# A two-layer attention and convolution kernel: the scale chains of both group norms and all low halves of y move to GpSimd, in a new order of work, with a new set-up, per-head weights and an end that is written out

## The chip, the core and the metric

The kernel runs on one core of a Trainium2 chip. A core has five engines that run on their own and wait for one another through semaphores: TensorE (PE, matrix products; its weight loads are shown as PEld), VectorE (DVE), ScalarE (ACT), GpSimd (POOL) and SyncE (SP), which here only issues DMAs. The metric is the device time of one execution in microseconds; the kernel before was run three times.

## The reference

x is 32 samples of 128 channels and 64x64 pixels, in f32. Two layers follow each other, both of the form x = x + layer(group_norm(x)), with 32 groups of 4 channels:

```python
def layer0(x, g, w_qkv, mem_kv, w_out, b_out):       # linear attention, 4 heads of 32
    xn = x / max(norm(x, axis=1), 1e-12) * g * C ** 0.5
    q, k, v = split(einsum('bchw,oc->bohw', xn, w_qkv), 3)      # (b, heads, 32, 4096)
    k, v = concat(mem_k, k), concat(mem_v, v)                   # 4 memory columns ahead
    q = softmax(q, axis=-2) * 32 ** -0.5                        # over a head's channels
    k = softmax(k, axis=-1)                                     # over the pixels
    out = (k @ v^T)^T @ q                                       # per head
    return einsum('bchw,oc->bohw', out, w_out) + b_out

def layer1(x, w3, w1, b):    # where (j - i) % 4 == 0 a 3x3 convolution, elsewhere 1x1
    return conv3x3(x, w3 * m3) + einsum('oi,bihw->bohw', w1 * ~m3, x) + b.sum(axis=1)

x = x + layer0(group_norm(x))
x = x + layer1(group_norm(x))
```

## The kernel before

Channels are the 128 partitions, in an order in which the channels with the same remainder by 4 stand together (4 residues of 32). A sample's 4096 pixels are the columns, cut in four units of 1024 (v = 0 to 3) or eight chunks of 512 (j = 0 to 7). Precise products are made in f16 with high and low halves: `high_u`, `high_k`, `high_q`, `high_y` (ScalarE) round to f16, and `low_u`, `low_k`, `low_q`, `low_y` subtract to get the rest, three products for one.

A sample goes through these stages. `load` (SyncE) brings it in two halves. `x_stats`, `x_moments` (VectorE) make means and squares, `group_means` (TensorE) averages over a group, and a chain of ten one-column steps, `seed` and `scale_shift` (VectorE), gives the scale; `group_norm_x` (GpSimd) applies it. `square`, `norm_sums`, `norm_log`, `norm_power`, `norm_parts` make 1/norm of each pixel, `inv_norm` spreads it to all channels and `normalise` multiplies. `rough_k` and `rough_q` are coarse drafts of keys and queries that only serve for maxima (`max_k`, `shift_k`, `row_k`, `max_q`, `rows_q`). `keys`, `exp_keys`, `context` make the context from u and its turned copies (`turn_u`, a transposing DMA); `queries`, `exp_queries`, `denominators`, `den_log`, `den_power`, `den_parts`, `den_broadcast`, `soften` make the queries. `weigh_context`, `turn_context`, `keep_turned`, `value_context`, `mask_context`, `mix_weights`, `split_mix` turn the context into one 128x128 matrix with the value and output weights in it, and `mix` and `residual` give y, the first layer's output. `square_y`, `y_moments`, `group_means` and a chain of twelve steps (`y_seed`, `y_scale`, the same `seed` and `scale_shift`) give the second norm's scale; `group_norm_y`, `high_y`, `low_y` apply it. `conv_dense` makes the central tap and the 1x1 part of a chunk in three products; `conv_ring` makes the other eight taps in 32 products of 96 rows, out of REP, a tile with copies of HI and LO that `replicate_high` and `replicate_low` (SyncE's DMAs) fill. `finish` adds the result to the image, and `store` writes it out. `low_y` is made by VectorE for units 0 and 2 and by GpSimd for 1 and 3.

Nothing schedules this at run time. Each engine runs a list of calls written out by hand, one `step(p, a, c, e)` for each of batch + 3 passes: in a pass, sample p is normed, a (the one before) goes through the attention, c (two before) is convolved up to chunk 4, and e (three before) gets its chunks 5 to 7. Every engine takes its instructions strictly in that order. TensorE's results lie in eight banks: three pairs of two (pair 2 is the convolution's, and the keys' and queries' in between) and two single ones. A product that reuses a bank waits for the engine that empties it.

## Time and profile before

| | us |
|---|---|
| three runs: median (lowest, highest) | 2020.36 (2018.03, 2023.75) |
| the profiled execution, its own time | 2011.88 |
| its span | 2010.1 |
| busy in it: TensorE, VectorE, ScalarE, GpSimd | 1882.8, 1676.3, 1361.0, 1321.8 |
| the load of half an image, issue to landing (median) | 4.8 |

The span goes from the first to the last instruction. An engine's busy time leaves out its waits and its bookkeeping. The profile's mean granted TensorE clock is 0.983 of full speed.

### The profile page before, as it was taken

To read this page: it belongs to the slowest core of one execution; us is meant where nothing else is said; L and a number is where in the kernel's file an instruction comes from. 1 tells how busy PE (TensorE), PEld (TensorE's weight loads), DVE (VectorE), ACT (ScalarE), POOL (GpSimd) and SP (SyncE) were. 2 spreads that over 40 slices of the span, in tenths; PEclk is the share of its full clock that TensorE was granted. 3 is DMA by queue.
4 is the path that set the end of the run, shared out by engine and by line. 5 is a ranking of instruction groups with operands and counts; after the bars stand their busy time and mean duration, and the time that the engine had idled before them with its cause. 6 is when DMAs were issued, how large, how long until landed. Compare 5 with 4: busy or idle time off the path is not lost.

```text
span 2010.1 us, 50737 instructions
## 1 busy us (share of the span) xinstructions
PE 1882.8 (94%) x21199; PEld 1017.6 (51%) x21199; DVE 1676.3 (83%) x3144; ACT 1361.0 (68%) x1476; POOL 1321.8 (66%) x737
## 2 busy tenths in 40 slices
PE   2889999999999999999999999999999999999995
PEld 0445545555544555554555554455554455555452
DVE  5688888888888888888888888888888888888862
ACT  2667668767667776766876766777766777676660
POOL 5566667776667676666776665777666767666652
PEclk9789999999999999999999999999999999999997
DMA  5358778787877797876878777778787778787665
GB/s 108 64 96 176 162 159 162 160 177 160 165 162 160 156 183 154 174 163 159 161 161 170 165 163 156 154 167 177 152 175 154 162 155 180 148 174 162 130 132 129
DMA packets 349427, 312.96 MB, mean 156 GB/s; under 512 B 299152, under 2 KB 299920, under 8 KB 341008
## 3 DMA queue, kind: packets, MB, share of 16 engines
q1 hardware_dynamic: 347712, 308.73, 73.8%
q8 instruction: 168, 2.75, 0.6%
q10 hardware_dynamic: 1168, 0.98, 0.2%
q14 instruction: 59, 0.48, 0.1%
q0 software_dynamic: 320, 0.01, 0.0%
HBM read 68.10 MB, written 67.11 MB: 67 GB/s over the span
## 4 chain that ended last, share of the span: by engine, by line
PE 66%; DVE 17%; SPq 9%; DMA 4%; issue 2%; ACT 1%; POOL 0%; ACTq 0%
PE pair_ps L813 21%; PE pair_ps L795 8%; PE pair_ps L756 6%; PE pair_ps L804 4%; PE bank_ps L710 4%; DVE u L1121 4%; DVE km L1124 3%; PE pair_ps L776 3%; SPq L320 2%; DVE yg_lo L1171 2%; SPq L333 2%; DVE image L1176 2%; DVE bn L1045 2%; PE bank_ps L786 2%; PE pair_ps L741 2%; PE bank_ps L765 2%
## 5 line engine op out<-in xcount | busy, mean ns | idle before, releaser
L813 PE MATMUL pair_ps<-replicas,w_rep 96*32 96x512 f16 x8192 | 490.5, 384 | 11.7 <-DMA replicas<-yg_lo 11.3
L441 POOL TENSOR_TENSOR u_lo<-u,u_hi 128x1024 f16<-128x1024 f32 x128 | 270.3, 2144 | 274.3 <-ACT u_hi L558 274.3
L444 POOL TENSOR_TENSOR exp_kT_lo<-exp_kT,exp_kT_hi 128x1024 f16<-128x1024 f32 x128 | 273.6, 2137 | 206.4 <-ACT exp_kT_hi L567 203.4
L813 PEld LDWEIGHTS pair_ps<-replicas,w_rep 96*32 96x32 f16 x8192 | 204.4, 96 | 260.1 <-issue 85.2
L447 POOL TENSOR_TENSOR u_lo<-exp_q,u_hi 128x1024 f16<-128x1024 f32 x128 | 272.6, 2141 | 45.5 <-ACT u_hi L573 44.7
L558 ACT ACTIVATE u_hi<-u 128x1024 f16<-128x1024 f32 x128 | 134.9, 1054 | 134.8 <-DVE u L1121 130.1
L1176 DVE SCALAR_TENSOR_TENSOR image<-pair_ps,image 128x512 f32<-128x512 f32 x256 | 176.0, 688 | 55.0 <-PE pair_ps L813 49.4
L437 POOL TENSOR_SCALAR u<-image,st 128x1024 f32<-128x1024 f32 x128 | 179.6, 1411 | 40.4 <-DVE st L1075 40.4
L564 ACT ACTIVATE exp_kT<-pair_ps,zcol 128x1024 f32<-128x1024 f32 x128 | 142.0, 1109 | 90.3 <-PE pair_ps L756 87.7
L573 ACT ACTIVATE u_hi<-exp_q 128x1024 f16<-128x1024 f32 x128 | 133.9, 1046 | 97.1 <-DVE exp_q L1163 97.1
L454 POOL TENSOR_TENSOR yg_lo<-u,yg_hi 128x1024 f16<-128x1024 f32 x64 | 152.9, 2390 | 68.5 <-ACT yg_hi L581 68.5
L1167 DVE SCALAR_TENSOR_TENSOR image<-pair_ps,b,image 128x1024 f32<-128x1024 f32 x128 | 164.2, 1283 | 26.9 <-PE pair_ps L795 23.7
L756 PE MATMUL pair_ps<-wqk_hi,u_hi 128*128 128x128 f16 x1024 | 181.5, 222 | 0.0
L765 PE MATMUL bank_ps<-uT_hi,exp_kT_hi 128*128 128x129 f16 x1024 | 180.0, 220 | 0.3 <-POOL exp_kT_lo L444 0.3
L756 PE MATMUL pair_ps<-wqk_lo,u_hi 128*128 128x128 f16 x1024 | 180.1, 220 | 0.0
L756 PE MATMUL pair_ps<-wqk_hi,u_lo 128*128 128x128 f16 x1024 | 180.1, 220 | 0.0
L768 PE MATMUL bank_ps<-uT_hi,exp_kT_lo 128*128 128x129 f16 x1024 | 179.7, 220 | 0.0
L767 PE MATMUL bank_ps<-uT_lo,exp_kT_hi 128*128 128x128 f16 x1024 | 179.5, 219 | 0.0
L1163 DVE TENSOR_TENSOR exp_q<-exp_q,pair_ps 128x1024 f32<-128x1024 f32 x128 | 152.7, 1214 | 31.1 <-PE pair_ps L717 31.1
L581 ACT ACTIVATE yg_hi<-image,st 128x1024 f16<-128x1024 f32 x128 | 158.0, 1237 | 16.0 <-DVE st L1080 12.3
L570 ACT ACTIVATE exp_q<-pair_ps,zcol 128x1024 f32<-128x1024 f32 x128 | 142.2, 1111 | 37.1 <-PE pair_ps L779 37.1
L450 POOL TENSOR_SCALAR u<-image,st 128x1024 f32<-128x1024 f32 x128 | 154.8, 1228 | 18.2 <-DVE st L1080 18.2
(179 smaller groups left out, 4601.2 us busy)
## 6 DMA issues: line engine op xcount, KB each, us to landing
image<-in_x SPq DMA_DIRECT2D x256, 256.0 KB, 4.8
out<-image SPq DMA_DIRECT2D x512, 128.0 KB, 2.3
replicas<-yg_hi SPq DMA_DIRECT2D x256, 165.0 KB, 3.6
replicas<-yg_hi SPq DMA_DIRECT2D x256, 107.2 KB, 2.3
replicas<-yg_lo SPq DMA_DIRECT2D x128, 165.0 KB, 4.1
replicas<-yg_lo SPq DMA_DIRECT2D x128, 107.2 KB, 2.3
uT_hi<-u_hi SPq DMA_TRANSPOSE x128, 4.4
uT_lo<-u_lo SPq DMA_TRANSPOSE x128, 4.2
```

What stands on the lines that cost most here:

```text
L437: pool.tensor_scalar(px(U, v), px(image(s), v), st[:, 0, 9:10], st[:, 0, 10:11], ALU.mult, ALU.add).then_inc(xg_ready, 1)
L441: pool.tensor_tensor(px(UL, v), px(U, v), px(UH, v), ALU.subtract).then_inc(ul_ready, 1)
L444: pool.tensor_tensor(KL[:, v % 2], KT[:, v % 2], KH[:, v % 2], ALU.subtract).then_inc(kl_ready, 1)
L447: pool.tensor_tensor(px(EL, v), px(EQ, v), px(EH, v), ALU.subtract).then_inc(el_ready, 1)
L756: mm = pe.matmul(bank[:, b * P:(b + 1) * P], u[:, c0:c0 + P], w[:, 1], start=False, stop=(b == 3 and n == 2), skip_group_check=True)
L765: pe.matmul(ps[:, 0:P + 1], hi, UTH[:, block, 0:P + 1], start=(v == 0 and b == 0), stop=False, skip_group_check=True)
L767: pe.matmul(ps[:, 0:P], hi, UTL[:, block], start=False, stop=False, skip_group_check=True)
L768: mm = pe.matmul(ps[:, 0:P + 1], lo, UTH[:, block, 0:P + 1], start=False, stop=(v == UNITS - 1 and b == UB - 1), skip_group_check=True)
L795: mm = pe.matmul(ps[:, (j % 2) * BANK:(j % 2 + 1) * BANK], w[:], e[:, j * BANK:(j + 1) * BANK], start=(n == 0), stop=(n == 2))
L813: mm = pe.matmul(conv_ps[32 * r:32 * r + 32, j % 2], w_rep[0:32 * SLOTS, tap, r], rep[:, j * ROWS + dy:(j + 1) * ROWS + dy, dx:dx + SIDE], ...
L1167: dve.scalar_tensor_tensor(out=unit, in0=ps[:], scalar=b01[:], in1=unit, op0=ALU.add, op1=ALU.add, accum_out=y_sums[:, v:v + 1]).then_inc( ...
L1176: dve.scalar_tensor_tensor(out=chunk, in0=conv_ps[:, j % 2], scalar=1.0 / W_SCALE, in1=chunk, op0=ALU.mult, op1=ALU.add).then_inc(out_read ...
```

## The change

GpSimd makes `seed` (without its copy) and `scale_shift` of both norms, and all four `low_y` of a sample; VectorE keeps the copy of the group means. The pass is cut at another place: a pass now runs from the third query draft of a to the second of p, so chunks 5 to 7 of c are in the same pass as the others, and e is only stored. The y chain of a sample starts at the end of the pass in which y is made. The last sample's convolution is a function of its own, `drain`, in which VectorE does `group_norm_y` and `low_y`, and SyncE and ScalarE share the copies. The value and output weights are multiplied once, per head, in the set-up (`fold_values`), so `value_context` and `mask_context` go and `mix_weights` becomes eight products of 32 rows. ScalarE does the reordering of the weights. The loops now run over batch + 1 passes. The core of the diff:

```diff
-            for s in range(batch + 3):
+            for s in range(batch + 1):
                 step(known(s), known(s - 1), known(s - 2), known(s - 3))
+            drain(batch - 1, batch - 2)
...
@@ SyncE
+            load(0, 0)
+            load(0, 1)
+            for h in range(2):
+                sp.wait_ge(x_in[h][0], at_load(0))
+            load(1, 0)
+            load(1, 1)
...
@@ GpSimd, in a pass
+                if c is not None:
+                    pool.wait_ge(y_stat, at(c, Y_STEPS, 5))
+                    y_scale(c)
+                    pool.wait_ge(y_stat, at(c, Y_STEPS, Y_STEPS))
+                    group_norm_y(c, 0)
+                if a is not None:
                     pool.wait_ge(uh_ready, at(a, UNITS, 4))
                     low_u(a, 3)
+                if c is not None:
+                    pool.wait_ge(yg_ready, at(c, UNITS, 1))
+                    pool.wait_ge(hi_ready, at(c, UNITS, 1))
+                    low_y(c, 0)
+                    group_norm_y(c, 1)
...
+                if p is not None and not first(p):
+                    pool.wait_ge(x_stat, at(p, X_STEPS, 4))
+                    x_scale(p)
...
@@ ScalarE, start of a pass
+                if c is not None:
+                    act.wait_ge(y_stat, at(c, Y_STEPS, Y_STEPS))
+                    high_y(c, 0)
+                if a is not None:
                     act.wait_ge(k_max, at(a, 8, 7))
                     exp_memory()
+                if c is not None:
+                    high_y(c, 1)
+                if a is not None:
                     act.wait_ge(kT_done, at(a, UNITS, 1))
-                    exp_keys(a, 0, pair_ps[2])
+                    exp_keys(a, 0, pair_ps[1])
...
@@ ScalarE, set-up
+            act.activation(perm_qkv, raw_qkv.rearrange("p t (i r) -> p t r i", r=RES), ACT.Copy).then_inc(setup_act, 1)
+            act.activation(perm_w1, raw_w1.rearrange("p (i r) -> p r i", r=RES), ACT.Copy).then_inc(setup_act, 1)
+            act.activation(perm_w3, raw_w3.rearrange("p (i r t) -> p t r i", r=RES, t=TAPS), ACT.Copy).then_inc(setup_act, 1)
...
@@ TensorE
             def mix_weights(ps):
-                pe.matmul(ps[:, 0:P], ctxT_sb[:], woT[:], start=True, stop=True).then_inc(mix_pe, 1)
+
+                for h in range(HEADS):
+                    q = slice(DH * h, DH * h + DH)
+                    pe.matmul(ps[q, 0:P], AT_sb[:, q], value_out[:, h], start=True, stop=False)
+                for h in range(HEADS):
+                    q = slice(DH * h, DH * h + DH)
+                    mm = pe.matmul(ps[q, 0:P], pkT_sb[:, q], memory_out[:, h], start=False, stop=True)
+                mm.then_inc(mix_pe, 1)
...
@@ TensorE, start and end of a pass
                 if a is not None:
+                    pe.wait_ge(kT_exp, at(a, UNITS, 1))
+                    rough_q(a, 2, pair_ps[1])
                     pe.wait_ge(q_max, at(a, 5, 1))
...
                     keys(a, 1, pair_ps[0])
...
+                    pe.wait_ge(q_max, at(a, 5, 2))
+                    rough_q(a, 3, pair_ps[2])
...
+                if p is not None:
+                    pe.wait_ge(k_max, at(p, 8, 3))
+                    rough_q(p, 0, pair_ps[0])
+                    pe.wait_ge(k_max, at(p, 8, 7))
+                    turn_k_max(bank_ps[1])
+                    pe.wait_ge(ul_ready, at(p, UNITS, 1))
+                    pe.wait_ge(k_max, at(p, 8, 8))
+                    keys(p, 0, pair_ps[1])
+                    if c is not None:
+                        pe.wait_ge(out_ready, at(c, CHUNKS, 8))
+                    rough_q(p, 1, pair_ps[2])
...
@@ VectorE
             def weigh_context(s, ps):
...
+                did(dve.tensor_tensor(z[:, 0:1], ps[:, P:P + 1], pk_sum[:], ALU.add), wait=False)
+                did(dve.tensor_copy(A_sb[:], ps[:, 0:P]))
+                did(dve.reciprocal(z[:, 1:2], z[:, 0:1]), wait=False)
...
             def split_mix(s, ps):
...
+                did(dve.tensor_scalar(MT_h[:], ps[:, 0:P], z[:, 1:2], None, ALU.mult))
...
@@ VectorE, the last sample
+            def drain(c, e):
+                dve.wait_ge(y_stat, at(c, Y_STEPS, Y_STEPS))
+                group_norm_y(c, 0)
+                dve.wait_ge(yg_ready, at(c, UNITS, 1))
+                dve.wait_ge(hi_ready, at(c, UNITS, 1))
+                last_low_y(c, 0)
+                group_norm_y(c, 1)
...
```

On GpSimd, in the middle of the program, a pass before reads like this (`u_lo<-u` is `low_u`, `exp_kT_lo` is `low_k`, `u<-image` is a group norm, L450 of y and L437 of x, `yg_lo` is `low_y`, `u_lo<-exp_q` is `low_q`):

```order
L441 TENSOR_TENSOR u_lo<-u,u_hi 128x1024 x4
L444 TENSOR_TENSOR exp_kT_lo<-exp_kT,exp_kT_hi 128x1024 x2
L450 TENSOR_SCALAR u<-image1,st 128x1024 x4
L444 TENSOR_TENSOR exp_kT_lo<-exp_kT,exp_kT_hi 128x1024
L454 TENSOR_TENSOR yg_lo<-u,yg_hi 128x16x64
L444 TENSOR_TENSOR exp_kT_lo<-exp_kT,exp_kT_hi 128x1024
L437 TENSOR_SCALAR u<-image0,st 128x1024 x2
L454 TENSOR_TENSOR yg_lo<-u,yg_hi 128x16x64
L437 TENSOR_SCALAR u<-image0,st 128x1024 x2
L447 TENSOR_TENSOR u_lo<-exp_q,u_hi 128x1024 x4
```

In the changed kernel the part from the last steps of the y chain (`st`) to the last `low_k` is:

```order
L512 TENSOR_SCALAR st<-st 128x1
L516 TENSOR_SCALAR st<-b1s,st 128x1
L517 TENSOR_SCALAR st<-st 128x1
L544 TENSOR_SCALAR u<-image0,st 128x1024
L535 TENSOR_TENSOR u_lo<-u,u_hi 128x1024
L548 TENSOR_TENSOR yg_lo<-u,yg_hi 128x16x64
L544 TENSOR_SCALAR u<-image0,st 128x1024
L538 TENSOR_TENSOR exp_kT_lo<-exp_kT,exp_kT_hi 128x1024 x2
L544 TENSOR_SCALAR u<-image0,st 128x1024
L548 TENSOR_TENSOR yg_lo<-u,yg_hi 128x16x64
L544 TENSOR_SCALAR u<-image0,st 128x1024
L538 TENSOR_TENSOR exp_kT_lo<-exp_kT,exp_kT_hi 128x1024
```

The y chain now stands between the third and the fourth `low_u`, and the y norm moved ahead of the key halves. Two more `low_y`, the last `low_k` and the ten steps of the x chain follow before the four `group_norm_x`.

On TensorE, around the first keys, before (L813 ring, L733 `rough_k`, L804 dense, L741 `rough_q`, L822 the turn of the key maximum, L749 and what follows `keys`):

```order
L733 MATMUL pair_ps<-u_hi,wqk_hi 128x512 x2
L804 MATMUL pair_ps<-yg_hi,w_mid 128x512 x2
L804 MATMUL pair_ps<-yg_lo,w_mid 128x512
L733 MATMUL pair_ps<-u_hi,wqk_hi 128x512 x2
L813 MATMUL pair_ps<-replicas,w_rep 32x512 x32
L741 MATMUL pair_ps<-wqk_hi,u_hi 128x128 x8
L822 MATMUL bank_ps<-ident_bf,kneg_bf 33x128
L741 MATMUL pair_ps<-wqk_hi,u_hi 128x128 x8
L749 MATMUL pair_ps<-krow,ones_bf 128x512 x2
```

and in the changed kernel (L982 ring, L898, L971, L906, L991 and L914 in the same roles):

```order
L898 MATMUL pair_ps<-u_hi,wqk_hi 128x512 x2
L971 MATMUL pair_ps<-yg_hi,w_mid 128x512 x2
L971 MATMUL pair_ps<-yg_lo,w_mid 128x512
L898 MATMUL pair_ps<-u_hi,wqk_hi 128x512 x4
L982 MATMUL pair_ps<-replicas,w_rep 32x512 x32
L906 MATMUL pair_ps<-wqk_hi,u_hi 128x128 x8
L991 MATMUL bank_ps<-ident_bf,kneg_bf 33x128
L914 MATMUL pair_ps<-krow,ones_bf 128x512 x2
```

The second draft left its place between the turn and the keys and stands behind the first keys, in the convolution's pair. On VectorE the rows of that stretch were (L1133 the row of the key maximum, L1137 the query maxima, L1092 to L1096 `y_moments`):

```order
L1176 SCALAR_TENSOR_TENSOR image2<-pair2_ps,image2 128x512
L1133 COPY krow<-bank1_ps 33x512
L1137 TENSOR_REDUCE qm<-pair1_ps 128x32
L1137 TENSOR_REDUCE qm<-pair0_ps 128x32
L1092 TENSOR_REDUCE st<-y_sums 128x1
L1093 TENSOR_REDUCE st<-y_squares 128x1
```

and are now:

```order
L1319 COPY krow<-bank1_ps 33x512
L1323 TENSOR_REDUCE qm<-pair0_ps 128x32
L1358 SCALAR_TENSOR_TENSOR image2<-pair2_ps,image2 128x512 x2
L1323 TENSOR_REDUCE qm<-pair2_ps 128x32
L1323 TENSOR_REDUCE qm<-pair1_ps 128x32
L1247 BN_STATS bn<-image2 128x6 x2
L1323 TENSOR_REDUCE qm<-pair2_ps 128x32
```

The finishes of the last two chunks (L1358) stand between the first and the second query maximum (L1323), and the first statistics of the next image (L1247) between the third and the fourth. On SyncE a pass had the load of the next image's first half ahead of everything else:

```order
L302 DMA image1<-in_x 32x2048 x4
L332 DMA_TRANSPOSE uT_hi<-u_hi 128x8x128
L333 DMA_TRANSPOSE uT_lo<-u_lo 128x8x128
L308 DMA out<-image1 32x1024 x8
L332 DMA_TRANSPOSE uT_hi<-u_hi 128x8x128
L333 DMA_TRANSPOSE uT_lo<-u_lo 128x8x128
L302 DMA image1<-in_x 32x2048 x4
```

It now has it behind the stores of units 0, 1 and 2 and the turned copies of the first two units:

```order
L312 DMA out<-image1 32x1024 x8
L333 DMA_TRANSPOSE uT_hi<-u_hi 128x8x128
L334 DMA_TRANSPOSE uT_lo<-u_lo 128x8x128
L312 DMA out<-image1 32x1024 x4
L333 DMA_TRANSPOSE uT_hi<-u_hi 128x8x128
L334 DMA_TRANSPOSE uT_lo<-u_lo 128x8x128
L306 DMA image1<-in_x 32x2048 x4
```

The wait of this load for the stores of the same buffer stands with it.

## Rows read from the trace of the kernel before

**Rows 1.** Table of stretches, the middle: from, to, length, each engine's busy time (instructions), clock, DMA
```profile
168.40:1897.30 1728.90, 1682.40 (x19200) 914.67 (x19198) 1502.46 (x2786) 1230.24 (x1334) 1176.24 (x638) 1.00 0.78 163
```

**Rows 2.** TensorE's waits in that stretch: waiting <- waited for, total, times, longest
```profile
PE pair_ps L717 <- DVE u L1121: 16.0, 29, 0.6
PE bank_ps L819 <- DVE st L1054: 15.0, 13, 1.2
```

**Rows 3.** Timeline of the start: start us, length us, engine, line, instruction [idle before]
```profile
20.80 4.62 POOL L457 TENSOR_SCALAR_AFFINE_SELECT minus_max<-minus_max 128x4096 bf16<-128x4096 bf16 x1
...
32.02 4.93 POOL L437 TENSOR_SCALAR u<-image,st 128x1024 f32<-128x1024 f32 x4 [6.59 <-DVE st L1075]
...
35.10 2.19 ACT L543 ACTIVATE exp_kT<-u,zcol 128x1024 f32<-128x1024 f32 x2
...
47.64 0.61 PE L717 MATMUL pair_ps<-parts,spread 32*128 32x512 bf16 x4 [6.08 <-DVE parts L1111]
```

**Rows 4.** Timeline of the end
```profile
1960.61 1.93 PE L813 MATMUL pair_ps<-replicas,w_rep 96*32 96x512 f16 x32
...
1964.38 0.27 DVE L1060 TENSOR_SCALAR st<-st 128x1 f32<-128x1 f32 x1
...
1967.49 4.64 ACT L581 ACTIVATE yg_hi<-image,st 128x1024 f16<-128x1024 f32 x4 [12.08 <-DVE st L1080]
...
1968.87 2.15 DVE L1171 TENSOR_TENSOR yg_lo<-u,yg_hi 128x1024 f16<-128x1024 f32 x1 [1.41 <-POOL u L450]
...
1980.63 5.66 PE L813 MATMUL pair_ps<-replicas,w_rep 96*32 96x512 f16 x64 [6.82 <-DMA replicas<-yg_lo]
```

**Rows 5.** Timeline of the start, GpSimd's small instructions
```profile
0.24 0.10 POOL L1401 MEMSET const-float32-0.0<- 128x1 f32 x1 [0.24 <-issue]
...
8.02 2.92 POOL L422 TENSOR_SCALAR_AFFINE_SELECT same_group<-same_group 128x128 f32<-128x128 f32 x7
```

**Rows 6.** Groups by line, GpSimd, the middle stretch: operation xcount | busy us, mean ns | idle before
```profile
L441 POOL TENSOR_TENSOR u_lo<-u,u_hi 128x1024 f16<-128x1024 f32 x116 | 245.1, 2145 | 244.8 <-ACT u_hi L558 244.8
L437 POOL TENSOR_SCALAR u<-image,st 128x1024 f32<-128x1024 f32 x116 | 164.0, 1422 | 32.8 <-DVE st L1075 32.8
L454 POOL TENSOR_TENSOR yg_lo<-u,yg_hi 128x1024 f16<-128x1024 f32 x58 | 138.3, 2384 | 62.5 <-ACT yg_hi L581 62.5
L450 POOL TENSOR_SCALAR u<-image,st 128x1024 f32<-128x1024 f32 x116 | 137.6, 1206 | 0.0
```

**Rows 7.** Groups by line, the whole span
```profile
L564 ACT ACTIVATE exp_kT<-pair_ps,zcol 128x1024 f32<-128x1024 f32 x128 | 142.0, 1109 | 90.3 <-PE pair_ps L756 87.7 <-POOL exp_kT_lo L444 1.1
L710 PE MATMUL bank_ps<-exp_kT,red_norm 128*32 128x512 f32 x512 | 94.4, 621 | 4.0 <-ACT exp_kT L543 3.9
L836 PE MATMUL bank_ps<-woT,ctxT_sb 128*128 128x128 f32 x64 | 15.9, 332 | 0.0
```

**Rows 8.** Timeline of one sample in the middle, first broadcast, then drafts and keys
```profile
1056.75 0.39 PE L717 MATMUL pair_ps<-parts,spread 32*128 32x512 bf16 x2
...
1068.37 0.62 PE L741 MATMUL pair_ps<-wqk_hi,u_hi 128*128 128x128 f16 x8
...
1068.49 0.69 DVE L1176 SCALAR_TENSOR_TENSOR image<-pair_ps,image 128x512 f32<-128x512 f32 x1
...
1068.92 0.23 PE L822 MATMUL bank_ps<-ident_bf,kneg_bf 128*33 128x128 bf16 x1
...
1069.09 0.62 PE L741 MATMUL pair_ps<-wqk_hi,u_hi 128*128 128x128 f16 x8
1069.19 0.42 DVE L1133 COPY krow<-bank_ps 33x512 bf16<-33x512 bf16 x1
1069.53 1.21 DVE L1137 TENSOR_REDUCE qm<-pair_ps 128x32 bf16<-128x1024 f32 x1
...
1069.76 0.39 PE L749 MATMUL pair_ps<-krow,ones_bf 1*128 1x512 bf16 x2
```

**Rows 9.** DMA issues: out<-in, queue, kind, count, KB each, median us to landing
```profile
image<-in_x SPq DMA_DIRECT2D x256, 256.0 KB, 4.8
```

894 lines of the change are left out of this document (506 added, 388 removed).

## The prediction

> **What bounds the kernel now.** I read the table of stretches first, then TensorE's waits, then the timeline at the places that the change touches. The reader is to see three things.
>
> First, the middle is a TensorE kernel. From the first rescaling (L1121) of the third sample to that of the last, 29 samples take 1728.9 us, 59.6 each, and TensorE is busy for 1682.4 of them, 58.0 a sample [rows 1]. Only 1.6 us a sample can be won without taking work off TensorE. VectorE has 51.8 us of work in a sample and GpSimd 40.6 [rows 1].
>
> Second, two thirds of that idle time have two places [rows 2]: the fourth broadcast waits for VectorE to empty its bank (16.0 us in all), and the mean product of the first norm waits for VectorE's statistics (15.0).
>
> Third, the two ends are long. At the start the first norm is applied only at 32.02 us, and the first broadcast is at 47.64 [rows 3]. At the end TensorE finishes the convolution of the last sample but one at 1962.5 (1960.61 + 1.93) and starts the ring of the last at 1980.63, 18.1 us later [rows 4].
>
> **The change, part by part.**
>
> *Start.* Today GpSimd has its constants at 25.4 us (20.80 + 4.62) and waits until 32.02 for the scale, since VectorE reorders the weights ahead of the chain; and ScalarE takes the first norm row only at 35.10, after the set-up [rows 3]. Changed: the reordering goes to ScalarE, the chain to GpSimd behind its constants, two memsets leave GpSimd, and the second image is loaded only when the first is in. Without the memset that ends at 20.80 and the smaller one the constants should be ready at about 21; ten chain steps (0.33 each, below) end at 24.3. The first unit is out at 25.5 (1.21 later), and ScalarE is free for it, 9.6 us earlier than 35.10. From 35.10 to 47.64 nothing on the path changes: the broadcast comes up to 9.6 us earlier. The rest of the set-up (taps, value products) lies in waits of that stretch, but some may show: I take 8.5, bounds 5 and 9.6.
>
> *First sample.* In the pass that follows, little overlaps. The new order puts the division row ahead of the context weights and drops a product step and a masking on the chain from the denominators to the mix. It adds a wait of the third query draft for the first key exponential (1.11 us [rows 7]) and the splitting of the convolution's weights behind the query maxima (some 3 us, partly under TensorE). I take 3 us gained, bounds 0 and 5.
>
> *Scale chains on GpSimd.* VectorE does the twelve steps of the y chain in 3.1 us, 1964.38 to 1967.49, 0.26 a step with its wait [rows 4]. GpSimd takes over 12 + 10 steps a sample. The trace has no such step there. From below: a memset of one column takes 0.10 [rows 5]; with the wait for the step before, 0.12 as between the selects, some 0.23. From above: seven dependent selects of 128x128 take 2.92, 0.42 each [rows 5], of which part is columns that a one-column step hasn't got; two scalars read from memory may eat that up. I take 0.33, in the middle; ends 0.23 and 0.45.
>
> *GpSimd's sum.* Twelve subtractions at 2.14, eight norms at 1.21, four low halves of y at 2.16: 25.7 + 9.7 + 8.6 = 44.0 us, and 22 x 0.33 = 7.3: 51.3 of 59.6 us, where there were 40.6. The norm of x is priced at the 1.21 of L450 and not at 1.42, the low half near a subtraction and not at 2.38 [rows 6]: the excess comes while VectorE makes its own low half, which takes 2.15 at 1968.87 beside GpSimd's norm [rows 4], and VectorE's part goes away.
>
> *Where the y chain ends.* Counted from a sample's first broadcast (time 0), by the new order with these durations: rescaled units at 1.65, 4.1, 5.75, 7.8; GpSimd's first three subtractions end at 4.95, 7.4, 9.55 (2.14 each, behind the high halves); the mean of y is copied at 9.15, so the chain runs from 9.6 to 13.6. Behind it ScalarE makes two high halves of y (1.16 each, four in 4.64 [rows 4]) and the memory exponential (0.4) before it may take the first key exponential, at 16.4; done 1.11 later, 17.5. TensorE's third query draft waits for that.
>
> *TensorE at the same place.* Today the first query draft starts 11.6 us after the first broadcast (1068.37 - 1056.75 [rows 8]). The new order puts one more ring (1.85) and a mean product (0.25) in between and takes the bank wait out (16.0/29 = 0.55): 13.2. The turn of the maximum follows 0.55 later, at 13.75 [rows 8]. Today a second draft then covers VectorE's copy of the row: keys follow the turn by 0.84 and TensorE stays busy. In the new order nothing stands between, so 0.84 less the turn's own 0.23 is idle: 0.6. The second draft now goes into the convolution's bank behind the keys, so it waits for a maximum (it starts 0.61 after the turn and takes 1.21) and two finishes at 0.69: 3.2 after the turn, where the keys end at 2.7: 0.5 idle. The third draft gets its turn at 17.6 and its bank at 17.5 to 17.6: just in time. With 0.3 for what such a walk leaves out, that is 1.4 us idle a sample, against 1.6 now, as the waits of [rows 2] have found other work in front: the fourth broadcast stands behind ring 5, the mean product at 36.9 with its statistics ready by 31.7.
>
> *TensorE's work.* The value products go: two of the kind of L836, 64 instructions in 15.9 us [rows 7], and a smaller one, six instructions and 1.1 to 1.5 us a sample. Eight small ones of 32 output rows come, 16 instructions. The nearest rows are the 32-row sums L710, 94.4/512 = 0.18 for four times the columns, and L836, 0.25 for the full width: 16 x 0.05 to 16 x 0.18 = 0.8 to 2.9. I take 1.1, near the low end since they too write 32 rows each. So no change in work: 58.0 + 1.4 = 59.4 us a sample, 0.2 less, 6 us over 30 samples.
>
> *Slack further on.* By the same walk the x chain runs from 37.8 (behind the last key subtraction) to 41.1, the norm and square of the first unit end at 43.5 where TensorE wants them at 44.1; the low halves of the queries end 1 to 2 us before their mixes. About 1 us of slack in all.
>
> *End.* The y chain of the last sample no longer waits for the last ring: its mean product stands behind ring 5, 4.4 us before the convolution's end (two rings of 1.93 and a dense step), and the chain ends about when the convolution does, not 5 us after it (1967.49). VectorE then makes norm and low half in turn, 0.8 + 2 x (1 + 1.3) = 5.5 us, and the copies, shared by two queues, need some 4.5 more: the ring can start about 10 us after the previous one, not 18.1. From there TensorE is bound as now. I take 8, bounds 5 and 11.
>
> *Sum.* Profiled execution 2011.9 (span 2010.1 + 1.8): - 8.5 - 3 - 6 - 8 = 1986.4. The runs' median, 2020.4, is 8.5 above the profiled execution; I carry that over: 1995 us.
>
> **Rivals.**
>
> *A: the chain on GpSimd is dear (slower).* Place: the wait of the third query draft for the key exponential, behind the y chain and two high halves. At 0.45 a step the y chain is 1.4 us longer, all of it idle TensorE, and the x chain 1.2 longer, just over the slack: 1.5 us a sample, 45 in all, and 2 at the ends: 2042. It decides from about 0.40 a step on: there 30 x 0.85 have used up the 25.5 us of the sum. For it: the walk has no room at that place. Against it: part of the select's 0.42 is columns.
> The Trainium skill, GPSIMD Engine Reference, section Performance versus the Vector engine, speaks against this change: elementwise work costs about twice VectorE's there, and "use DVE for elementwise" stays its rule. By that rule a step would be an estimated 0.51 and the time about 2085. The trace agrees for the low halves (2.38), and bears less of it out for the norms, 1024 columns in 1.21.
>
> *B: the middle gets shorter too.* At 0.25 a step and with the small products at 0.8 the period is 58.9: 15 us less, 1980. For it: VectorE loses some 9 of 51.8 us (22 steps of 0.26, two low halves) and holds little up. Against it: it needs two low prices, and walks leave waits out.
>
> *C: a late load.* Half an image is now loaded behind two turns of u in SyncE's queue, where today it stands first in the pass: issued at 13.3 to 15, landed 4.8 later [rows 9], at 19.9, where VectorE wants it at 19.7, between two query maxima. A queue that is 1 us late costs some 0.8 us a sample, 24 in all: 2019. For it: no room. Against it: the maximum behind it is due only 1.3 us later.
>
> **How the numbers follow.** The forecast (ends shorter, middle nearly level) 0.48, own range 1983 to 2010; A 0.22, B 0.18, C 0.12. A difference under 0.3% (6 us) can't be told from none here: 2014.3 to 2026.4 is no change. Faster: 0.44 of the forecast's, all of B, 0.03 of C: 0.65. Same: 0.03 + 0.03 (A) + 0.05 (C): 0.11. Slower: 0.24. The range goes from below B to A's price: 1974 to 2042.
>
> **What would show it.** Right: the first broadcast at 38 to 41 us; chain steps on GpSimd 0.28 to 0.38 from start to start; a period of 59.2 to 59.7 with TensorE's idle time in front of the keys and of the second draft; ring 0 of the last sample 9 to 12 us after the ring before. Wrong: steps over 0.40 and TensorE waiting for the key exponential (A), VectorE's statistics waiting for the image's DMA (C), a period under 59 (B).

## The result and the profile after

| | before | after |
|---|---|---|
| median, 18 runs each | 2021.92 us (2017.26 to 2026.94) | 2016.68 us (2013.28 to 2017.45) |
| ratio | | 0.9974, interval 0.9966 to 0.9982 |
| profiled execution | 2011.88 us | 2017.05 us |
| its span | 2010.1 us | 2015.3 us |
| VectorE, GpSimd busy in the middle, per sample | 51.8, 40.6 us [rows 1] | 42.7, 50.0 us |

The change makes the kernel 0.26% faster, less than the 0.3% below which the prediction would speak of no change. The forecast was 1.3%, 1995 us. Three things need an explanation: the ends, which got shorter about as forecast; the middle, which got longer; and that the profiled execution got slower by 5.2 us while the median fell by 5.2.

The row of the table of stretches for the middle, from VectorE's first rescaling of the third sample to that of the last (from and to, length, each engine's busy time with its instructions, clock, DMA share, GB/s):

```profile
160.99:1909.75 1748.76, 1674.29 (x19492) 896.18 (x19491) 1237.99 (x2060) 1233.41 (x1334) 1450.38 (x1334) 1.00 0.79 162
```

29 samples in 1748.76 us are 60.30 each, where before they took 59.62 [rows 1]. TensorE's work fell, from 58.01 to 57.73 us a sample; its idle time rose from 1.6 to 2.57. TensorE's waits in that stretch say where it is (waiting, waited for, total us, times, longest):

```profile
PE bank_ps L872 <- ACT exp_kT L642: 21.4, 29, 0.7
PE pair_ps L914 <- DVE krow L1319: 17.4, 29, 0.6
PE pair_ps L906 <- ACT exp_kT L672: 14.9, 29, 0.5
PE pair_ps L906 <- DVE image L1358: 11.6, 29, 0.4
PE pair_ps L898 <- DVE km L1309: 6.4, 29, 0.2
```

The first and the third are not in the forecast's walk: 0.74 us a sample of the first norm's sum waiting for ScalarE's square (L642), and 0.51 of the third query draft waiting for the first key exponential (L672). Both stand behind a scale chain on GpSimd. The second (0.60, keys behind the copy of the row) and the fourth (0.40, second draft behind its bank) are as forecast (0.6 and 0.5). The waits of [rows 2] are gone.

The start, from the timeline (start us, length us, engine, line, instruction, idle before). It answers to [rows 3]:

```profile
16.21 4.62 POOL L481 TENSOR_SCALAR_AFFINE_SELECT minus_max<-minus_max 128x4096 bf16<-128x4096 bf16 x1
...
24.78 4.74 POOL L531 TENSOR_SCALAR u<-image,st 128x1024 f32<-128x1024 f32 x4
26.01 2.34 ACT L642 ACTIVATE exp_kT<-u,zcol 128x1024 f32<-128x1024 f32 x2 [3.28 <-POOL u L531]
...
38.97 0.61 PE L881 MATMUL pair_ps<-parts,spread 32*128 32x512 bf16 x4 [4.07 <-DVE parts L1296]
```

GpSimd's constants are ready at 20.83, its first norm starts at 24.78 instead of 32.02, and the first broadcast comes at 38.97 instead of 47.64.

The end, answering to [rows 4]:

```profile
1972.89 0.38 POOL L497 TENSOR_SCALAR st<-st 128x1 f32<-128x1 f32 x1 [10.38 <-DVE st L1272]
...
1974.85 1.93 PE L982 MATMUL pair_ps<-replicas,w_rep 96*32 96x512 f16 x32
...
1977.39 2.38 ACT L689 ACTIVATE yg_hi<-image,st 128x1024 f16<-128x1024 f32 x2 [9.90 <-POOL st L517]
1978.74 1.23 DVE L1366 TENSOR_TENSOR yg_lo<-u,yg_hi 128x1024 f16<-128x1024 f32 x1 [0.44 <-ACT yg_hi L689]
...
1988.05 6.95 PE L982 MATMUL pair_ps<-replicas,w_rep 96*32 96x512 f16 x64 [6.13 <-DMA replicas<-yg_lo]
```

The last chain starts before the last ring of the sample ahead, and the next ring starts at 1988.05, 11.3 us after that ring's end (1974.85 + 1.93), where it was 18.1.

So the 5.2 us of the span are made up like this. From the first rescaling of each sample to that of the next: start 48.3 to 39.6 (-8.7), first pass 59.2 to 58.9 (-0.3), second pass 60.9 to 62.5 (+1.6), 29 middle samples 1728.8 to 1748.8 (+19.9), what follows the last rescaling 112.8 to 105.6 (-7.2). 26 of the 30.7 us between the forecast and the measured profiled execution lie in the middle, where 6 us less were forecast and 19.9 more were measured.

The y chain in the middle, with what stands behind it, in the changed kernel:

```profile
1074.57 0.36 POOL L497 TENSOR_SCALAR st<-st 128x1 f32<-128x1 f32 x1
...
1076.04 0.27 POOL L511 TENSOR_SCALAR st<-st 128x1 f32<-128x1 f32 x1
1076.40 0.34 POOL L510 TENSOR_SCALAR st<-st 128x1 f32<-128x1 f32 x1
...
1078.73 0.29 POOL L517 TENSOR_SCALAR st<-st 128x1 f32<-128x1 f32 x1
...
1079.05 1.25 ACT L689 ACTIVATE yg_hi<-image,st 128x1024 f16<-128x1024 f32 x1 [5.15 <-POOL st L517]
1080.48 1.23 ACT L689 ACTIVATE yg_hi<-image,st 128x1024 f16<-128x1024 f32 x1
1081.61 1.10 ACT L672 ACTIVATE exp_kT<-pair_ps,zcol 128x1024 f32<-128x1024 f32 x1
```

Twelve steps from 1074.57 to 1079.05, 4.48 us or 0.373 a step: 0.19 to 0.36 of work and some 0.09 between one step and the next that needs it. The x chain of the same pass, with VectorE's work beside it:

```profile
1102.69 0.38 POOL L497 TENSOR_SCALAR st<-st 128x1 f32<-128x1 f32 x1 [0.32 <-DVE st L1260]
...
1104.49 0.75 DVE L1296 SCALAR_TENSOR_TENSOR nrm<-part,cut,nrm 128x512 f32<-128x512 bf16 x1
1104.68 0.77 POOL L510 TENSOR_SCALAR st<-st 128x1 f32<-128x1 f32 x1
...
1105.76 0.75 DVE L1296 SCALAR_TENSOR_TENSOR parts<-part,cut,nrm 128x512 bf16<-128x512 bf16 x1
1105.95 0.78 POOL L510 TENSOR_SCALAR st<-st 128x1 f32<-128x1 f32 x1
...
1107.55 2.37 POOL L531 TENSOR_SCALAR u<-image,st 128x1024 f32<-128x1024 f32 x2
```

Ten steps take 4.86 us, 0.486 each. The product L510 takes 0.34 in the y chain and 0.77 twice here, each time beside VectorE's split of the reciprocal denominators (L1296; den and nrm are one buffer).

### The profile page after: what moved, and what is told of

It is laid out like the page before. It is cut to its first block, busy times and chain, and to the rows that moved or that the text cites. A ratio compares the mean times of both kernels' runs of the same rounds, so it can differ in the third digit from the quotient of the medians.

```text
span 2015.3 us, 51224 instructions
## 1 busy us (share of the span) xinstructions
PE 1875.9 (93%) x21521; PEld 999.6 (50%) x21521; DVE 1387.7 (69%) x2342; ACT 1369.7 (68%) x1480; POOL 1604.6 (80%) x1495
## 4 chain that ended last, share of the span: by engine, by line
PE 58%; POOL 22%; ACT 10%; DVE 6%; issue 4%; DMA 0%; ACTq 0%; POOLq 0%
PE pair_ps L982 10%; PE pair_ps L943 8%; PE pair_ps L921 7%; POOL u_lo L535 7%; PE pair_ps L962 6%; PE bank_ps L872 4%; ACT yg_hi L689 4%; PE pair_ps L971 4%; POOL st L510 4%; PE bank_ps L953 3%; POOL st L511 3%; PE pair_ps L946 3%; PE bank_ps L930 2%; PE bank_ps L933 2%; DVE image L1352 2%
## 5 line engine op out<-in xcount | busy, mean ns | idle before, releaser
L982 PE MATMUL pair_ps<-replicas,w_rep 96*32 96x512 f16 x8192 | 522.0, 384 | 6.1 <-DMA replicas<-yg_lo 6.1
L982 PEld LDWEIGHTS pair_ps<-replicas,w_rep 96*32 96x32 f16 x8192 | 209.4, 96 | 264.5 <-issue 89.9
L1247 DVE BATCH_NORM_STATS2 bn<-image 128x6 f32<-128x512 f32 x256 | 161.0, 681 | 200.9 <-DMA image<-in_x 200.5
L548 POOL TENSOR_TENSOR yg_lo<-u,yg_hi 128x1024 f16<-128x1024 f32 x124 | 254.0, 2060 | 0.0
L642 ACT ACTIVATE exp_kT<-u,zcol 128x1024 f32<-128x1024 f32 x128 | 146.2, 1142 | 154.7 <-POOL u L531 151.8
L1358 DVE SCALAR_TENSOR_TENSOR image<-pair_ps,image 128x512 f32<-128x512 f32 x256 | 172.4, 682 | 40.5 <-PE pair_ps L982 39.1
L1323 DVE TENSOR_REDUCE qm<-pair_ps 128x32 bf16<-128x1024 f32 x128 | 152.9, 1214 | 30.8 <-PE pair_ps L906 30.8
L675 ACT ACTIVATE exp_kT_hi<-exp_kT 128x1024 f16<-128x1024 f32 x128 | 135.4, 1057 | 44.9 <-PE bank_ps L933 42.8
L971 PE MATMUL pair_ps<-yg_hi,w_mid 128*128 128x512 f16 x512 | 156.8, 388 | 6.2 <-DVE yg_lo L1366 3.3
```

The costliest lines, as they stand in the source:

```text
L548: pool.tensor_tensor(inner(LO, v), rows(px(YG, v)), inner(HI, v), ALU.subtract).then_inc(lo_ready, 1)
L971: mm = pe.matmul(conv_ps[:, j % 2], w_mid[:, w], data[:, j * ROWS + 1:(j + 1) * ROWS + 1, 1:1 + SIDE], start=(n == 0), stop=False, skip_gr ...
L982: mm = pe.matmul(conv_ps[32 * r:32 * r + 32, j % 2], w_rep[0:32 * SLOTS, tap, r], rep[:, j * ROWS + dy:(j + 1) * ROWS + dy, dx:dx + SIDE], ...
```

## The experiments

*Theory 1.* The chains are dearer on GpSimd than 0.33 us a step, and at both places their length goes straight into TensorE's idle time. *Rival.* The loss of the middle is the new order's own (its cut, its banks, its waits for the key row), wherever the chains stand and however long they are. All periods below are from one rescaling to the same one of the next sample, mean of the middle samples of the profiled execution.

**Shorter chains.** Two Newton rounds instead of three, with a seed and terms fitted to two; one chain at a time:

```diff
-                for n, (old, new) in enumerate(((6, 7), (7, 6), (6, 9))):
+                two = slot in (1,)
+                terms = TWO_TERMS if two else RSQRT_TERMS
+                for n, (old, new) in enumerate(((6, 7), (7, 9)) if two else ((6, 7), (7, 6), (6, 9))):
```

(Slot 1 is y, slot 0 is x; the seed changes too.)

> The changed kernel with two Newton rounds in place of three in the y chain (10 steps on GpSimd instead of 12, with a seed and terms to match; the scale is then good to about 5e-6). Theory 1 (the price of the chain steps on GpSimd ends as TensorE's idle time): the y chain gets 0.8 us shorter (2 x 0.40), the third query draft's wait for the first key exponential, 0.51 us a sample, goes, the period falls from 60.30 to about 59.8 and the time by some 15 us. Theory 2 (the new order's own gaps make the period, the chain lies beside them): period 60.2 to 60.3, time within 4 us of the changed kernel's.

> The same in the x chain alone (8 steps instead of 10). Theory 1: the x chain gets about 1.0 us shorter, the wait of the first norm sum for the first square (0.74 us a sample, behind ring 1) goes, period 59.6, the time about 22 us shorter than the changed kernel's. Theory 2: no change of the period.

| | median us | ratio to before | period |
|---|---|---|---|
| changed kernel | 2016.68 | 0.9974 | 60.30 |
| y chain of 10 steps | 2005.97 | 0.9940 (0.9923 to 0.9956) | 59.98 |
| x chain of 8 steps | 1990.84 | 0.9868 (0.9846 to 0.9890) | 59.50 |

The last row stands for three executions (1989.50 to 1994.50). A fourth took 9247.54 us, for a reason that no trace shows, and is left out of the median.

TensorE's waits with the short x chain, 25 samples in 300 to 1800 us:

```profile
PE pair_ps L923 <- DVE krow L1328: 15.0, 25, 0.6
PE pair_ps L915 <- ACT exp_kT L681: 12.7, 25, 0.5
PE pair_ps L915 <- DVE image L1367: 10.0, 25, 0.4
PE pair_ps L907 <- DVE km L1318: 5.5, 25, 0.2
```

The wait for the first square is gone, the wait for the key exponential (here L681) is untouched. With the short y chain it is the other way round: the square's wait stays (18.5 us, 25 times), the exponential's falls from 0.5 to 0.2. Two steps of the y chain are worth 0.32 us a sample, two of the x chain 0.80. The y chain got some 0.8 shorter and gave back less than half of that, because ScalarE then waits for TensorE's own keys:

```profile
1076.07 1.11 ACT L681 ACTIVATE exp_kT<-pair_ps,zcol 128x1024 f32<-128x1024 f32 x1 [0.36 <-PE pair_ps L930]
```

So about 0.2 of the 0.51 us of the third draft's wait are there with the shorter chain too, and only 0.32 are the y chain's.

**The chains back on VectorE, in the new order**, one at a time. VectorE makes the x chain behind its copy of the group means, or the y chain behind its own:

```diff
                     x_seed(p, bank_ps[1])
+                    dve.wait_ge(x_stat, at(p, X_STEPS, 4))
+                    x_scale(p)
```

(The same call goes from GpSimd, whose norm now waits for its own last low half in its place.)

> The x chain is back on VectorE, between the copy of the means and the parts of the denominators; all else as changed. Theory 1: the chain takes 2.6 us and not 4.9, the first norm ends 2.2 us earlier and the wait of 0.74 goes, but the parts of the denominators start 1.2 us later than their input is there and the first broadcast waits some 0.6: period 60.1 to 60.3, GpSimd's idle time up by 2 us. If the parts' delay is hidden by other work: 59.6. Theory 2: 60.3 or more, as nothing is gained at all.

> The y chain is back on VectorE, right behind the copy of the means, between the first and the second key maximum; all else as changed. Theory 1: the chain takes 3.1 us and not 4.5 and the wait of 0.51 goes, but it stands in front of three key maxima that TensorE waits for: drafts and the turn of the maximum come 2.5 to 2.8 us later, period 62 to 63, 55 to 80 us slower. So VectorE is a worse home for it in this order, though its steps are cheaper. Theory 2: the same sign, it can't tell the two apart.

Measured: x chain back 2121.37 us, ratio 1.0507 (1.0484 to 1.0530), period 63.8; y chain back 2145.69 us, ratio 1.0626 (1.0596 to 1.0656), period 64.7. The first missed by far. VectorE's timeline there:

```profile
1029.42 0.16 DVE L1292 COPY st<-bank_ps 128x2 f32<-128x2 f32 x1 [3.78 <-PE bank_ps L985]
...
1031.97 0.21 DVE L1273 TENSOR_SCALAR st<-st 128x1 f32<-128x1 f32 x1
1032.10 0.42 DVE L1327 CAST part<-nrm 128x512 bf16<-128x512 f32 x1
1032.55 1.57 DVE L1328 SCALAR_TENSOR_TENSOR nrm<-part,cut,nrm 128x512 f32<-128x512 bf16 x1
1034.16 1.32 DVE L1327 CAST part<-nrm 128x512 bf16<-128x512 f32 x1
```

Copy and chain took 2.7 us (1029.42 to 1032.10), as expected. But GpSimd's four norms (from 1032.29) now run beside the two splits, whose cast goes from 0.42 to 1.32 and whose subtraction from 0.75 to 1.57; the first broadcast (L878) waits 3.1 us in each sample for these parts. In the y case TensorE waits for the key maxima on VectorE (`km`, 69.5 us over 24 samples, 2.9 each; 2.5 to 2.8 were expected).

These waits are not the whole loss. The granted TensorE clock fell as well, in some samples and not in others. Two samples of the run with the x chain back, one after the other (the third last number is the clock):

```profile
1439.64:1504.93 65.29, 60.36 (x676) 31.50 (x675) 47.34 (x82) 42.86 (x46) 47.45 (x36) 0.95 0.70 149
1504.93:1567.46 62.53, 57.60 (x676) 31.03 (x674) 47.34 (x81) 42.79 (x46) 47.41 (x36) 1.00 0.75 156
```

In the first, TensorE is busy for 0.17 of the 2.5 us from 1482.0 on, and the clock is 0.50 (1.2 of 2.4 GHz) from 1484.5 to 1489.0; in the second the same wait passes without it. Nine of the 29 samples keep the full clock and take 62.5 to 62.9, 2.2 or more over the changed kernel; the other 20 take 64.2 to 65.3. With the y chain back, the seven samples at full clock take 62.7, inside the expected 62 to 63, and the others 64.2 to 67.9. So the waits cost some 2.3 us a sample in either run, and the lower clock behind them 1.3 and 2.1 more.

The rival falls in one respect: in this order each chain is better off on GpSimd than at the place on VectorE that was tried.

**ScalarE's first key exponential ahead of the second high half of y.**

```diff
-                if c is not None:
-                    high_y(c, 1)
                 if a is not None:
                     act.wait_ge(kT_done, at(a, UNITS, 1))
                     exp_keys(a, 0, pair_ps[1])
+                if c is not None:
+                    high_y(c, 1)
+                if a is not None:
...
```

> The changed kernel with one exchange on ScalarE: the first key exponential ahead of the second high half of y, three Newton rounds kept. Theory 1 (the third query draft waits 0.51 us a sample for this exponential, which stands behind the y chain and two high halves): the wait goes, and the later high half is wanted only by the next ring: period 60.3 to 59.9 to 60.0, 10 us less, about 2006 us, ratio 0.994. Rival (the time only moves on to the x chain, which has the last word in the period): period 60.2 to 60.3, 2014 to 2017 us, ratio 0.997 to 0.999.

2007.00 us, ratio 0.9934 (0.9917 to 0.9951), period 60.02: theory 1. The wait for the exponential fell to 4.6 us in 25 samples; the one for the square stayed (19.1).

**All of it together.**

> The changed kernel with two Newton rounds instead of three in both scale chains (10 and 8 steps instead of 12 and 10; the seed and the terms are refitted, what is computed is the same to the kernel's precision) and with ScalarE's first key exponential taken ahead of the second high half of y. Theory 1 (the chains' length on GpSimd ends as idle time of TensorE, in series at two places of a sample): the gains of the two short chains add, 0.32 and 0.80 us a sample, and the exchange gives back what is left of the third draft's wait, 0.1 to 0.2: period 59.0 to 59.2, 34 us below the changed kernel, about 1980 us, ratio to the kernel before 0.978 to 0.983. Rival (the two places share their slack, and the wait for the key row, 0.6 a sample, and for the image are a floor): no more than the short x chain alone gave, period 59.5, 1992 us, ratio 0.987.

1979.74 us, ratio 0.9801 (0.9783 to 0.9820), period 59.20. Its waits in the same 25 samples:

```profile
PE pair_ps L924 <- DVE krow L1329: 15.0, 25, 0.6
PE pair_ps L916 <- DVE image L1368: 10.0, 25, 0.4
PE pair_ps L908 <- DVE km L1319: 5.5, 25, 0.2
PE pair_ps L916 <- ACT exp_kT L681: 4.6, 25, 0.2
```

The gains of the two short chains add (0.32 + 0.80 = 1.12; measured 1.10). The exchange adds nothing to them: it and the short y chain take away the same 0.3 us, and the 0.1 to 0.2 expected on top did not come. What is left of TensorE's idle time, 1.5 us a sample, is near the 1.4 that the forecast had for the changed kernel. This version is 2.0% faster than the kernel before and 1.8% faster than the changed one.

**The control: two Newton rounds in the kernel before.**

> The kernel before with two Newton rounds instead of three in both chains, on VectorE, nothing else: the control for the short chains. Theory 1 (chain length costs the changed kernel because a step on GpSimd is dear and its place has no room): here two steps of 0.26 fewer in each chain are worth at most 0.2 us a sample, 2014 to 2021 us, ratio 0.997 to 1.0. Rival (chain length is what bounds both kernels, wherever the chain stands): 0.5 to 1 us a sample, 1990 to 2005 us, ratio 0.985 to 0.992.

2013.17 us, ratio 0.9960 (0.9944 to 0.9975), 8.8 us. Theory 1 had at most 0.3%, the rival 0.8% or more: it is nearer to theory 1, and a little over its edge. So of the 2.0% above some 0.4 would have come without the change. The profiled execution of this control does not show the gain: its period is 59.66 where it was 59.62, and TensorE waits for the first norm's statistics more often than before (13 times, [rows 2]):

```profile
PE bank_ps L826 <- DVE st L1061: 20.4, 18, 1.1
```

Its waits for the copies of y's low halves grew too, from 2.9 to 10.6 us. Its samples with the wait shown mostly take 59.7 where they took 60.2 before, and most of those without it 58.7 to 58.9, as before. So the gain may lie in the samples with the wait, which the next experiment explains; that isn't shown.

**Each part of the change alone, in the old order.** Chains on GpSimd, each ahead of the norm that uses it:

```diff
+                    pool.wait_ge(y_stat, at(c, Y_STEPS, 5))
+                    y_scale(c)
                     pool.wait_ge(y_stat, at(c, Y_STEPS, Y_STEPS))
                     group_norm_y(c, 0)
...
+                    pool.wait_ge(x_stat, at(p, X_STEPS, 4))
+                    x_scale(p)
                     pool.wait_ge(x_stat, at(p, X_STEPS, X_STEPS))
```

> The kernel before in its old order, with one part of the change alone: both scale chains on GpSimd, each in front of the group norm that uses it; VectorE only copies the two sums. Theory 1 (a chain on GpSimd costs 0.37 to 0.49 us a step against 0.26, which is 1.3 us more for the y chain and 2.2 for the x chain, in any order that has no more room): 0.5 to 1.5 us a sample more, 2036 to 2065 us, ratio 1.007 to 1.022. Rival (the old order has the room, the loss of the middle is made by the new order): 2016 to 2026 us, ratio 0.998 to 1.003; it would be under 1 if VectorE's freed 6 us a sample were worth something.

The low halves of y, all four on GpSimd:

```diff
+                    pool.wait_ge(hi_ready, at(c, UNITS, 1))
+                    pool.wait_ge(yg_ready, at(c, UNITS, 1))
+                    low_y(c, 0)
                     pool.wait_ge(hi_ready, at(c, UNITS, 2))
                     pool.wait_ge(yg_ready, at(c, UNITS, 2))
                     low_y(c, 1)
```

> The kernel before with one other part of the change alone: all four low halves of y on GpSimd (the even ones right ahead of the odd ones), the chains stay on VectorE. Theory 1 (in the kernel before the low half on VectorE and the one on GpSimd run at the same time in every sample, and slow one of them: in 13 of 29 samples of its profiled execution VectorE's takes 3.89 us instead of 1.87, its statistics come 2.0 later, and the period is 60.23 instead of 58.9 to 59.4; that makes both its wait of 15 us and the 10 us between its runs): the periods become equal, the runs lie within 4 us of each other, and where GpSimd's 4.1 us more leave the rings alone the period is 58.9: 2005 us, ratio 0.992. Rival (GpSimd's queue has no room for two more low halves in the old order; key and query halves behind them come 2 to 4 us later): period 60.5 to 62, 2045 to 2090 us, ratio 1.012 to 1.034; equal periods here too.

Chains alone: 2191.45 us, ratio 1.0853 (1.0830 to 1.0877), period 65.4. Both theories missed: the loss is 5.8 us a sample, not 1. Its first two waits of TensorE, 300 to 1900 us:

```profile
PE bank_ps L814 <- POOL exp_kT_lo L489: 46.6, 48, 1.5
PE pair_ps L825 <- ACT exp_q L619: 27.9, 24, 1.2
```

There the context sums wait twice a sample for GpSimd's low halves of the keys, which stand in GpSimd's queue behind the y chain and the norms. The 12 steps of the y chain take 4.6 us there, near the 4.48 of the changed kernel, so the steps are not dearer: the place costs more. These two waits are some 3 of the 5.8 us. TensorE's busy time rose too, from 58.01 to 59.87 us a sample at full clock, and why is open.

Low halves alone: 2071.34 us, ratio 1.0237 (1.0219 to 1.0255), period 61.6. That is the rival's number. Its way is not shown: TensorE's longest waits are for VectorE's copy of the context (39.1 us in 24 samples) and its parts (19.1), those for GpSimd's low halves of the keys 3.5 in all.

Alone the two moves make a sample 5.8 and 2.0 us longer; both at once, in the new order and with the products folded, it is 0.7 longer. The order and the folded products pay for most of their price (no run tells the two apart), the ends (-8.7 and -7.2 us) for the rest.

The run with the low halves alone also bears on the 10 us between the profiled execution of before and its median. The kernel before has two kinds of samples, short and long ones. Its timeline in a short one and in a long one:

```profile
254.16 1.87 DVE L1171 TENSOR_TENSOR yg_lo<-u,yg_hi 128x1024 f16<-128x1024 f32 x1
254.90 3.05 POOL L454 TENSOR_TENSOR yg_lo<-u,yg_hi 128x1024 f16<-128x1024 f32 x1
...
256.36 0.27 DVE L1054 TENSOR_SCALAR st<-st 128x1 f32<-128x1 f32 x1
...
1863.87 3.89 DVE L1171 TENSOR_TENSOR yg_lo<-u,yg_hi 128x1024 f16<-128x1024 f32 x1
1864.61 2.07 POOL L454 TENSOR_TENSOR yg_lo<-u,yg_hi 128x1024 f16<-128x1024 f32 x1
...
1868.09 0.28 DVE L1054 TENSOR_SCALAR st<-st 128x1 f32<-128x1 f32 x1
```

The first low half of a sample on VectorE and the first on GpSimd always meet. Either GpSimd's takes 3.05 and VectorE's at most 1.87, or GpSimd's takes 2.07 and VectorE's 2.6 to 3.9. Then the statistics behind it come up to 2.0 us later, the mean product waits up to 1.2 ([rows 2], L819, 13 times), and the sample takes 60.2 or 60.3 instead of 58.9 to 59.5. In the profiled execution 13 of 29 samples were long. With no low half on VectorE every sample of the middle but one has the same length (61.56), and the four runs of that kernel lie within 2.9 us, where eleven of the kernel before, taken with it, spread over 10.9. That other executions of before have more long samples, some nine for 10 us, fits this, but it is not shown: their traces weren't taken.

**Is it VectorE that makes two steps of the x chain slow?** Two kernels answer. Each shortens the subtraction of one pair of splits (L1296 serves both pairs) to 64 of its 512 columns from the second sample on; it leaves out the other 448, which keep old values, so neither computes the reference. First the splits of the norm's row:

> The changed kernel with VectorE's subtraction in the two splits of the first norm's row over 64 of its 512 columns (from the second sample on the other columns of the split's rest keep old values). Theory 1 (the two GpSimd steps of the x chain that take 0.77 us instead of 0.34 do so because this VectorE operation, two inputs from SBUF, 0.75 us, runs beside them): they fall to 0.34 to 0.45, the chain from 4.86 to about 4.1, TensorE's wait for the first norm sum from 0.74 to 0.1, period 59.5 to 59.7, about 1995 us, ratio 0.986 to 0.990. Rival (a product of three small operands is a slow step on GpSimd in itself, or it is delayed by its place): steps stay at 0.77, the wait stays, period 60.1 to 60.3, 2008 to 2017 us.

2013.42 us, period 60.30 and steps of 0.77 as before. As it turned out, these splits aren't beside the chain, so the run says nothing on either theory; it shows that a shorter split of the norm's row is worth nothing in the middle. Then the splits of the softmax denominators' reciprocal, which are beside the chain:

```diff
-                split_part(den, parts if n else den, n, chain(den_dve, s, 4, 2 * n), n == 1)
+                did, rest = chain(den_dve, s, 4, 2 * n), parts if n else den
+                w = slice(0, BANK if first(s) else 64)
+                did(dve.tensor_copy(part[:], den[:]))
+                did(dve.scalar_tensor_tensor(out=rest[:, w], in0=part[:, w], scalar=cut[:, n:n + 1],
+                                             in1=den[:, w], op0=ALU.mult, op1=ALU.add), wait=n != 1)
```

> The changed kernel with VectorE's subtraction in the two splits of the softmax denominators' reciprocal over 64 of its 512 columns (from the second sample on the other columns keep old values). The run with small splits of the norm's row missed its aim: the splits beside the x chain are these. Theory 1 (the two GpSimd steps of 0.77 us are so long because this VectorE operation, two inputs from SBUF, 0.75 us, runs beside them): they fall to 0.34 to 0.45, the chain from 4.86 to about 4.1, TensorE's wait for the first norm sum from 0.74 to 0.1, period 59.5 to 59.7, 1993 to 2000 us. Rival (a product of three small operands at this place is slow in itself): steps stay at 0.77, the wait stays, period 60.1 to 60.3, 2008 to 2017 us.

```profile
1094.66 0.28 DVE L1306 SCALAR_TENSOR_TENSOR nrm<-part,cut,nrm 128x64 f32<-128x64 bf16 x1
...
1094.85 0.60 POOL L510 TENSOR_SCALAR st<-st 128x1 f32<-128x1 f32 x1
...
1095.95 0.34 POOL L510 TENSOR_SCALAR st<-st 128x1 f32<-128x1 f32 x1
...
1097.12 1.19 POOL L531 TENSOR_SCALAR u<-image,st 128x1024 f32<-128x1024 f32 x1
```

One step fell to 0.34, the other, which still meets a cast and the shortened subtraction, to 0.60; the chain is 4.25 us long (1092.87 to 1097.12) instead of 4.86, TensorE's wait for the square falls from 0.74 to 0.14, the period is 59.71 and the time 1998.60 us, ratio 0.9903 (0.9873 to 0.9934). Theory 1 holds: chain, wait and period all got shorter by 0.6 us, so this meeting alone costs 0.59 us a sample, 18 us in all. That these splits are ready earlier is not what helps: no wait for them is among the waits of the changed kernel in the middle.

**One more exchange**, finishes of the convolution ahead of the first query maximum:

```diff
                     row_k(p, bank_ps[1])
-                    max_q(p, 0, pair_ps[0])
                 if c is not None:
...
                     finish(c, 7)
+                if p is not None:
+                    max_q(p, 0, pair_ps[0])
```

> The kernel with both short chains and the key exponential ahead, and on VectorE the last two finishes of the convolution ahead of the first query maximum. Theory 1 (0.4 us a sample of the idle time of TensorE that is left is the second query draft waiting for its bank, behind this maximum and the two finishes): the bank is free 1.2 us earlier, the wait goes, the maximum 1.3 later still ends ahead of the third draft: period 59.2 to 58.8 to 59.0, 1968 to 1974 us, ratio 0.973 to 0.976. Rival (the third draft takes over the wait): period 59.2 to 59.4, 1979 to 1986 us, ratio 0.980 to 0.983.

1979.93 us, ratio 0.9814 (0.9787 to 0.9841), period 59.19 where it was 59.20: the second draft's wait for its bank (10.0 us) is gone, and the third draft's for the exponential went from 4.6 to 19.0. The rival holds; 0.2 + 0.4 is one slack seen from two sides.

## Why the prediction was wrong

Taken in the order of its steps, in the profiled execution: it had 1986.4, measured were 2017.05.

- *Start*, 8.5 us forecast: 8.7. Right, and for its reason (GpSimd's constants at 20.8, chain at 0.38 a step, norm at 24.78).
- *First sample*, "I take 3 us gained, bounds 0 and 5": 0.3, and 1.6 lost in the pass behind it, which the sum did not have. In the first pass TensorE waits 3.0 us for the second sample's first square, behind the x chain, as in the middle. The gain was spent there.
- *Scale chains on GpSimd*, "I take 0.33, in the middle; ends 0.23 and 0.45". **This is the term that failed.** The y chain takes 0.373 a step, inside the bounds, and the x chain 0.486, outside them. With two steps fewer in each chain and the exchange on ScalarE the middle gets 1.10 us a sample shorter, which is more than the 0.9 by which it missed the forecast (60.30 against 59.4); 0.59 of it goes when the x chain no longer meets VectorE's split at full length. The bounds came from a memset and a select, neither of which meets VectorE; that two steps would be doubled by VectorE's split was not asked, though [rows 4] had such a meeting in it (2.15 for a low half that takes 1.23 alone). The prediction used that row for GpSimd's long operations only.
- *Where the y chain ends*, "just in time": the place was right. 12 x (0.373 - 0.33) is 0.52 us and TensorE waits 0.51, but that they agree is luck: with the chain 0.8 shorter 0.2 of the wait stayed, behind the keys themselves. So the walk was off by that much here, and the chain accounts for 0.32.
- *Slack further on*, "about 1 us of slack in all" for the x chain: ten steps are 1.56 longer than taken, which leaves 0.56 of wait by that slack; measured 0.74. So the slack was 0.8. This chain, which the sum took for free, is the dearer one: 0.80 us a sample for two of its steps.
- *GpSimd's sum*: norm 1.193, low half 2.06, forecast 1.21 and 2.16; busy 50.0 a sample, forecast 51.3. Right: busy time was never what bound it.
- *TensorE's work*, "no change": 0.28 us a sample less. The sixteen small products were taken at 1.1 us; they measure 0.84 (L1004 and L1007, 13.9 and 13.1 us for 32 samples).
- *Idle time*, 0.6 + 0.5 + 0.3: 0.60 + 0.40 + 0.22, and on top the two waits above. 57.73 + 1.22 + 0.51 + 0.74 = 60.20 of the 60.30 measured.
- *End*, 8 forecast: 7.2; the ring 11.3 us after the one ahead, 9 to 12 forecast.
- *The carry-over of 8.5 us* from the profiled execution to the median: wrong too, and it was luck that it hid a part of the miss. The profiled execution of after lies 0.4 us from its median, so the 8.5 is not an offset that stays. It is most likely the long samples of the kernel before, which go with the low halves on VectorE; the traces that would show it weren't taken. Without the 8.5 the forecast would have been further off, 30 us and not 22.

Of the rivals, A had the mechanism and the place ("the wait of the third query draft for the key exponential"), and a price of 1.5 us a sample where 1.25 were measured. It put most of that on the y chain, where the short chains show 0.32 for y and 0.80 for x. Its point of decision, 0.40 a step, was for both chains alike: y stayed under it, x went over, and all 22 steps together take 0.42. B needed two low prices and had one, that of the small products (0.84 against its 0.8). C: VectorE does wait for the image now, 200.5 us in all, but TensorE never for VectorE there.

The Trainium skill, GPSIMD Engine Reference, section Performance versus the Vector engine, puts elementwise work at about twice VectorE's. By rows a chain step went from 0.26 to 0.37, 1.4 times, where nothing met it, and to 0.49, 1.9 times, where VectorE did; the first is below that rule, the second near it, for another reason.

What stays open: what of the second pass's 1.6 us is the x chain and what the clock (0.84 against 0.86 granted there), since with the short x chain this pass took 59.3 at 0.88, with the smaller splits of the norm's row 60.1 at 0.89, and with the exchange on ScalarE 62.4 at 0.84. No run has the new order with both chains and the low halves of y left where they were, so what the order alone is worth is open too.

## What to carry to other kernels

Ask of every short dependent chain that is moved what the other elementwise engine does at that time, and price its steps from rows where the two meet, not from the nearest undisturbed ones; behind a walk that ends "just in time" or with little slack, what such a chain takes longer can become TensorE's idle time. Moving work to an engine with room can need an order made for it: alone, in the old order, the two moves cost 8.5% and 2.4% here. And where the runs of a kernel spread, look for two lengths of its loop before an offset is carried over.
